# The MLP of a two-layer transformer block takes two units of 128 tokens at once, with the first product in rounded halves

## What was changed

Units are taken in pairs. In an odd iteration, once the second unit of a pair has its normalised and transposed rows, the first product runs for both units (256 columns), by `mm3`: the rows' rounded part is a copy by ScalarE, the rest a subtraction by VectorE, and w1 is cut once per layer. Its eleven blocks go through the two banks in six pieces (gates g01, g23, g4 with the tail, then a01, a23, a4). In the next even iteration the second product runs for both units, f32 as before, one bank for each unit. x1 of both units is copied into x2 by a DMA, so that x2 is added in place. The Gelu results go into `hid` itself; buffers of attention are shared (`pT` in `prob`, `row_invT` in `oT`) to make room. The last step of a unit comes one iteration later, and the loop has one more iteration at its end.

```diff
-            for i in range(UNITS, UNITS + 3):
+            for i in range(UNITS, UNITS + 4):
                 body(Unit(i // 2, i % 2, i))
...
+        def pairs(i):
+
+            n = i.low // 2
+            return (Chunk(i.k - 1, n - 1) if i.c == 1 and 1 <= n < UNITS // 2 + 1 else None,
+                    Chunk(i.k - 2, n - 2) if i.c == 0 and 2 <= n < UNITS // 2 + 2 else None)
...
+            def turned_h(m):
+
+                act.wait_ge(mlp_pe.sem, mlp_pe.at("ht", m))
...
+                    ins = act.activation(hT_f[:, c, :], mlp_bank[1][:, c * P:(c + 1) * P], ACT.Identity,
+                                         bias=offset[:, c:c + 1], scale=gain[:, c:c + 1])
+                ins.then_inc(mlp_act.done("hf"), 1)
...
+                copy(halved(hT[:, 0, :, m.parity, :]), hT_f).then_inc(mlp_act.done("hh"), 1)
...
+            def gated(p, step, b, blocks):
+
+                bias = b1_cols(pair_layer(p))
+                dve.wait_ge(hid_pe.sem, hid_pe.at(step, p))
+                dve.wait_ge(hid_act.sem, hid_act.at("g4", p))
+                for n, j in enumerate(blocks):
+                    ins = dve.scalar_tensor_tensor(hid[:, j, :], b[:, n * 2 * P:(n + 1) * 2 * P],
+                                                   bias[:, j:j + 1], hid[:, j, :], ALU.add, ALU.mult)
+                ins.then_inc(hid_dve.done(step), 1)
...
+            def low_h(m):
+
+                dve.wait_ge(mlp_act.sem, mlp_act.at("hh", m))
+                dve.tensor_tensor(halved(hT[:, 1, :, m.parity, :]), hT_f, hT[:, 0, :, m.parity, :], ALU.subtract)\
+                   .then_inc(mlp_dve.done("hl"), 1)
...
-            def hidden(m, b, at, first, count):
-
-                for j in range(count):
+            def hidden(p, step, b, blocks):
+
+                for n, j in enumerate(blocks):
                     for c in range(DC):
-                        ins = mm(b[:, (at + j) * P:(at + j + 1) * P], w1_s[:, c, (first + j) * P:(first + j + 1) * P],
-                                 hT_n[:, c, :], c == 0, c == DC - 1)
-                return ins
+                        ins = mm3(b[:, n * 2 * P:(n + 1) * 2 * P], w1_s[:, :, c, j * P:(j + 1) * P],
+                                  hT[:, :, c, :, :].rearrange("p a t i -> p a (t i)"), c == 0, c == DC - 1)
+                ins.then_inc(hid_pe.done(step), 1)
...
-                if m is not None:
-                    first_gates(m)
-                if m is not None:
-                    hidden(m, mlp_bank[1], 0, 0, 4).then_inc(mlp_pe.done("a0"), 1)
+                if first is not None:
...
+                    pe.wait_ge(mlp_dve.sem, mlp_dve.at("hl", m))
...
+                    hidden(first, "g01", mlp_bank[0], (GATE0, GATE0 + 1))
+                    pe.wait_ge(mlp_act.sem, mlp_act.at("hf", m))
+                    hidden(first, "g23", mlp_bank[1], (GATE0 + 2, GATE0 + 3))
+                if second is not None:
+                    if m is not None:
+                        pe.wait_ge(mlp_act.sem, mlp_act.at("hf", m))
+                    mlp_out(second, 0, mlp_bank[1], 0, HC)
...
+                if first is not None:
+                    pe.wait_ge(hid_act.sem, hid_act.at("g01", first))
+                    hidden(first, "g4", mlp_bank[0], (GATE0 + 4, HC - 1))
...
+                if first is not None:
+                    pe.wait_ge(hid_act.sem, hid_act.at("g23", first))
+                    hidden(first, "a01", mlp_bank[1], (0, 1))
...
+                if first is not None:
+                    pe.wait_ge(hid_dve.sem, hid_dve.at("tail", first))
+                    hidden(first, "a23", mlp_bank[0], (2, 3))
+                if second is not None:
+                    mlp_out(second, 1, mlp_bank[0], 3, HC)
...
+                if first is not None:
+                    pe.wait_ge(hid_dve.sem, hid_dve.at("a01", first))
+                    hidden(first, "a4", mlp_bank[1], (4,))
```

More of the change, by code:

```diff
@@ L406, in build @@
         QKV_CUT = {0: 0, NW: 1}
+        W1_CUT = {2: 0, NW + 2: 1}
+        W1_PARTS = ((slice(0, W1_BLOCKS * P),),
+                    (slice(0, HID), slice(HID - TAIL + TAIL_ROW, HID + TAIL_ROW), slice(GATE0 * P, W1_BLOCKS * P)))
         POOL_SETUP = 7
@@ L538, in body @@
                 mix, _, y = linear(i)
+                first, second = pairs(i)
                 if 2 <= i.low + 1 < NW:
@@ L588, in body @@
                     rows = row(w)
[L589 to L594, removed]
                     sp.wait_ge(s_stored, 16 * (w.number() + 1))
+                    if w.low > 0:
+                        sp.wait_ge(fin_dve.sem, fin_dve.at("out", w.back(1)))
                     sp.dma_start(s_in[:, :], s_d[rows, :]).then_inc(s_loaded, 16)
@@ L602, in body @@
                 if mix is not None:
+                    sp.wait_ge(mix_pool.sem, mix_pool.at("ksmear", mix))
+                    for top, end in SHIFTS:
+                        sp.dma_start(k_prev[top + 1:end + 1, :], k_carry[top:end, :]).then_inc(k_shifted, 16)
+                if mix is not None:
                     sp.wait_ge(mix_dve.sem, mix_dve.at("kadd", mix))
                     sp.dma_start(k_prev[0:1, :], k_carry[P - 1:P, :]).then_inc(k_shifted, 16)
-                if mlp_u is not None and mlp_u.low == NW - 1:
-                    sp.wait_ge(mlp_pe.sem, mlp_pe.at("ga", mlp_u))
-                    load_w1(1)
+                if first is not None:
+                    if first.back(1).exists():
+                        if pair_layer(first.back(1)) == 0:
+                            sp.wait_ge(x2_stored, 32 * first.number())
+                        else:
+                            sp.wait_ge(fin_dve.sem, fin_dve.at("u", window(fin)))
+                    sp.wait_ge(att_dve.sem, att_dve.at("x1", mlp_u))
+                    sp.dma_start(x2[:, :, :], x1[:, :, :]).then_inc(x1_kept, 16)
+                if fin is not None and i.c == 1:
+                    w = window(fin)
+                    sp.wait_ge(fin_dve.sem, fin_dve.at("out", w))
+                    sp.dma_start(out_f[row(w), :], x_in[:, :]).then_inc(out_stored, 16)
                 if proj is not None and proj.low == NW - 1:
@@ L614, in body @@
                     sp.wait_ge(att_dve.sem, att_dve.at("x1", a))
-                    for first, last in SHIFTS:
-                        sp.dma_start(x1_shift[first + 1:last + 1, p, :], x1[first:last, p, P:D])\
+                    for top, end in SHIFTS:
+                        sp.dma_start(x1_shift[top + 1:end + 1, p, :], x1[top:end, p, P:D])\
                           .then_inc(shifted[p], 16)
@@ L622, in body @@
                         sp.dma_start(x1_shift[0:1, 1 - p, :], last).then_inc(shifted[1 - p], 16)
[L623 to L626, removed]
+                if second is not None and pair_layer(second) == 0:
+                    for t in range(2):
+                        sp.wait_ge(out_dve.sem, out_dve.at(f"x{t}", second))
+                        sp.dma_start(x2_d[row(i.back(4 - t)), :], x2[:, t, :]).then_inc(x2_stored, 16)
+                if fin is not None and i.c == 0:
+                    w = window(fin)
+                    sp.wait_ge(fin_dve.sem, fin_dve.at("out", w))
+                    sp.dma_start(out_f[row(w), :], x_in[:, :]).then_inc(out_stored, 16)
+                if first is not None and first.low == NW // 2 - 1:
+                    sp.wait_ge(hid_pe.sem, hid_pe.at("a4", first))
+                    load_w1(1)
                 if att_u is not None and att_u.low == NW - 1:
@@ L629, in body @@
                     load_wo(1)
-                if mlp_u is not None and mlp_u.low == NW - 1:
-                    sp.wait_ge(mlp_pe.sem, mlp_pe.at("w2", mlp_u))
+                if second is not None and second.low == NW // 2 - 1:
+                    sp.wait_ge(out_pe.sem, out_pe.at("w1", second))
                     load_w2(1)
@@ L815, in turned @@
                 act.wait_ge(att_pe.sem, att_pe.at("t" + step, a))
[L816 to L824, removed]
+                h = STEP_HEADS[step][0]
@@ new lines, in turned @@
+                copy(prob[:, h:h + 3:2, :], b[:, :].rearrange("p (j i) -> p j i", j=2)).then_inc(att_act.done("t" + step), 1)
+            def turned_h(m):
+                act.wait_ge(mlp_pe.sem, mlp_pe.at("ht", m))
+                if m.low == 0:
+                    act.wait_ge(setup_dve.sem, setup_dve.at("mlp_cols", ONCE))
+                gain, offset = norm_cols(6 + 2 * layer(m)), norm_cols(7 + 2 * layer(m))
+                for c in range(DC):
+                    ins = act.activation(hT_f[:, c, :], mlp_bank[1][:, c * P:(c + 1) * P], ACT.Identity,
+                                         bias=offset[:, c:c + 1], scale=gain[:, c:c + 1])
+                ins.then_inc(mlp_act.done("hf"), 1)
+                if m.back(2).exists():
+                    act.wait_ge(hid_pe.sem, hid_pe.at("a4", Chunk(m.k - 2, m.low // 2 - 1)))
+                act.wait_ge(mlp_act.sem, mlp_act.at("hf", m))
+                copy(halved(hT[:, 0, :, m.parity, :]), hT_f).then_inc(mlp_act.done("hh"), 1)
```

(103 more changed lines are left out.)

199 lines of the change are left out of this document (104 added, 95 removed).

## The computation

```python
DIM, DEPTH, HEADS, DIM_HEAD, WINDOW = 256, 2, 8, 64, 128
HID = int(DIM * 4 * 2 / 3)                      # 682
def _layer(x, wqkv, qs, ksc, wo, lg, lb, w1, b1, w2, b2):
    ...
    x = x + o @ wo
    h = shift_token(x)
    mu = h.mean(-1, keepdims=True)
    var = h.var(-1, keepdims=True)
    h = (h - mu) / jnp.sqrt(var + 1e-05) * lg + lb
    h = h @ w1 + b1                             # 256 -> 1364: the first product
    a, g = jnp.split(h, 2, axis=-1)
    h = a * jax.nn.gelu(g, approximate=False)
    x = x + h @ w2 + b2                         # 682 -> 256: the second product
    return x
...
g = _silu(_L0_ffn_ref(xn, ...))                 # 2 layers over 4096 tokens
x = x + s * g
```

## The kernel as it stood

| what | before |
| --- | --- |
| time, median of 3 runs | 1915.78 us (1911.82 to 1915.8) |
| the profiled execution's own time | 1913.63 us |
| its span | 1911.9 us |
| TensorE (PE) busy | 1869.6 us, 98% |
| VectorE (DVE) busy | 1522.7 us, 80% |
| ScalarE (ACT) busy | 1210.9 us, 63% |
| GpSimd (POOL) busy | 969.2 us, 51% |
| chain of waits that ended last | PE 86%, issue 5%, DVE 5%, ACT 2% |
| granted TensorE clock | 9 tenths or more in all 40 slices |

### Profiler output for the unedited kernel

One profiled execution on the slowest core, in us unless ns is written; L12 is line 12 of the kernel. 1 busy time (PEld: TensorE's weight loads), 2 busy tenths in 40 slices (PEclk: granted clock), 3 DMA queues, 4 the chain that ended last, 5 costly groups with the idle time before them and its releaser, 6 DMA issues.

```text
span 1911.9 us, 47395 instructions
## 1 busy us (share of the span) xinstructions
PE 1869.6 (98%) x14922; PEld 1638.6 (86%) x14922; DVE 1522.7 (80%) x4570; ACT 1210.9 (63%) x2796; POOL 969.2 (51%) x941
## 2 busy tenths in 40 slices
PE   5899999999999999999999999999999999999998
PEld 3788888888888888888888888888888898888887
DVE  5887787887877877878877788878788887788875
ACT  3565666666656756656666567666666666666664
POOL 2554545645545545446455455454455554464552
PEclk9999999999999999999999999999999999999999
DMA  6011000010000100000211111110111111111100
GB/s 203 20 35 31 22 27 27 25 33 21 29 27 22 33 30 22 27 27 26 67 62 50 40 35 43 36 34 29 41 36 44 36 33 30 41 36 44 36 27 29
DMA packets 81410, 72.47 MB, mean 38 GB/s; under 512 B 13998, under 2 KB 74604, under 8 KB 81356
## 3 DMA queue, kind: packets, MB, share of 16 engines
q1 hardware_dynamic: 81356, 71.79, 12.3%
HBM read 42.38 MB, written 16.78 MB: 31 GB/s over the span
## 4 chain that ended last, share of the span: by engine, by line
PE 86%; issue 5%; DVE 5%; ACT 2%; POOL 1%; DMA 1%; SPq 0%; DVEq 0%; POOLq 0%; ACTq 0%
PE bank L1460 50%; PE bank L1465 19%; PE bank L1472 13%; PE bank L1507 3%; ACT xT L784 1%; DVE mix_work L1073 1%; DMA k_prev<-k_carry 0%; DVE prob L1014 0%; DVE mix_work L1312 0%; POOL small_h L660 0%; POOL small_y L660 0%; POOL k_carry L720 0%; DVE mix_work L1072 0%; DVE wqkv_s L1187 0%; DVE xh L1001 0%
## 5 line engine op out<-in xcount | busy, mean ns | idle before, releaser
L1460 PE MATMUL bank<-hT_n,w_s 128*128 128x128 f32 x2816 | 357.3, 279 | 2.8 <-ACT hT_n L881 0.9
L1460 PEld LDWEIGHTS bank<-hT_n,w_s 128*128 128x128 f32 x2816 | 333.7, 192 | 24.3 <-issue 11.1
L809 ACT ACTIVATE prob<-prob,row_min 128x256 f32<-128x256 f32 x512 | 257.4, 508 | 150.4 <-DVE row_min L1014 149.5
L1465 PE MATMUL bank<-wqkv_s,xT 128*128 128x512 f32 x1152 | 318.4, 412 | 3.8 <-DVE xT L1198 1.3
L1465 PEld LDWEIGHTS bank<-wqkv_s,xT 128*128 128x128 f32 x1152 | 206.7, 191 | 53.0 <-DVE wqkv_s L1187 3.0
L660 POOL TENSOR_TENSOR inv_norm<-sq_clip,half_neg 128x8 f32<-128x8 f32 x128 | 233.1, 1821 | 7.7 <-DVE sq_clip L1260 7.6
L710 POOL TENSOR_TENSOR rot_other<-raw,rot_t 128x256 f32<-128x256 f32 x256 | 184.4, 751 | 94.8 <-ACT raw L784 94.8
L1014 DVE CUSTOM_DVE_ANT_0 prob<-bank,table,inv_norm 128x256 f32<-128x256 f32 x512 | 226.5, 479 | 1.3 <-issue 0.9
L1460 PE MATMUL bank<-w_s,hid 128*128 128x256 f32 x768 | 200.0, 384 | 0.0
L660 POOL TENSOR_TENSOR small_y<-small_y,half_neg 128x1 f32<-128x1 f32 x32 | 17.9, 559 | 333.5 <-DVE small_y L1451 333.5
L1472 PE MATMUL bank<-table,prob 128*128 128x128 f32 x1280 | 183.0, 274 | 1.6 <-ACT pT L784 1.2
(11 more groups left out here) (179 smaller groups left out, 4099.9 us busy)
## 6 DMA issues: line engine op xcount, KB each, us to landing
k_prev<-k_carry SPq DMA_DIRECT2D x32, 224.0 KB, 2.5
x_s<-in_L_attn_x SPq DMA_DIRECT2D x32, 128.0 KB, 2.1
rot_s<-in_rotary SPq DMA_DIRECT2D x64, 64.0 KB, 2.0
rows_normalised<-xh SPq DMA_DIRECT2D x32, 128.0 KB, 1.7
y_n<-rows_normalised SPq DMA_DIRECT2D x32, 128.0 KB, 2.1
x_between_layers<-x SPq DMA_DIRECT2D x32, 128.0 KB, 1.7
s_between_passes<-s_out SPq DMA_DIRECT2D x32, 128.0 KB, 1.7
x_s<-x_between_layers SPq DMA_DIRECT2D x32, 128.0 KB, 2.1
```

The source lines that it names most:

```text
L809: ins = act.activation(prob[:, h, :], prob[:, h, :], ACT.Exp, bias=row_min[:, h:h + 1], scale=-1.0, accum_out=row_sum[:, h:h + 1])
L1460: return pe.matmul(out, lhsT, rhs, start=first, stop=last)
L1465: ins = pe.matmul(out, halved(left[:, a]), halved(right[:, b]), start=first and n == 0, stop=last and n == 2)
```

## Forecast, written ahead of the run

The prediction took TensorE, busy 98% of the span, to bound the kernel: 1916 us - 97 (first product) + 8 (w1 cutting, extra iteration) + 25 (waits) = 1852 us, 8 in 10 between 1815 and 1895; faster 0.87, same 0.04, slower 0.09.

## On the chip

Run time went up by 2.2%.

| what | before | after |
| --- | --- | --- |
| time, median | 1913.8 us (4 runs, 1910.11 to 1915.8) | 1957.38 us (4 runs, 1947.87 to 1958.54) |
| ratio to before, 95% interval | | 1.0216, 1.0197 to 1.0234 |
| the profiled execution's own time | 1913.63 us | 1958.54 us |
| its span | 1911.9 us | 1956.7 us |
| TensorE busy | 1869.6 us, 98% | 1826.3 us, 93% |

The change made the kernel 2.2% slower. TensorE's busy time fell by 43.3 us, and the span grew by 44.8 us: TensorE works less and stands still more.

A forecast was written before the change was run, and what follows sets the result against it.

The forecast's parts named there:

- The new subtraction was set equal to what gating saves: VectorE and ScalarE nearly even: half as many gating operations, of 256 columns, save something like what the new subtraction adds.
- Waits forecast at 0.8 us a pair, 25 us in all: Odd iterations: the first product waits for a longer chain and its six pieces hand two banks to and fro.
- The gain of 89 to 104 us on the first product: First product, 357.3 us before: 2112 records of 256 columns would take 253 to 268 us; gain taken as 97.
- the forecast 120 to 127 ns: First product: price of one new 256-column record, held to be the same as a record of the present f32 form.
- The tail: 8 us forecast: Given back: cutting w1 twice and one more iteration at the end with a second product by itself, some 8 us.
- The strongest way to the other side: VectorE sets the pace of odd iterations; five handovers cost 0.7 us each, 112 us, ending near 1939 us; slower overall: 0.09.
- The 27.05 of 30 us: VectorE's busy time in odd iterations of the kernel before, against 22.30 of 29.70 us in the even one.

## Looking back

### Why the prediction was wrong

**The main cause.** A gain was forecast (1852 us) and a loss came (1957.38 against 1913.8 us), because TensorE waits 83.8 us in all for two pieces of VectorE's work that the change put at the wrong moment: 50.6 us for the subtraction that makes the rounded rest of the rows, and 33.2 us behind the linear attention's decayed scores, which a moved sum delays. With the subtraction reading one operand from PSUM, and the moved sum put into an idle spot of the odd iteration, the same kernel took 1894.44 us against 1912.49 us, and 26.2 us of the waits were left: the change would then have been a gain of 0.9%. The first edit alone gave 1920.22 us and the second alone 1929.55 us. Some 8 us of each of these steps down from 1957.38 us come from a clock drop in the tail of the change's profile, which the other profiles do not have; in a pair of iterations of the second layer, where no clock differs, the edits took away 1.11 and 0.81 us alone and 1.94 us together.

**The new subtraction was set equal to what gating saves: this was the costly step.** The forecast held that half as many gating operations, of 256 columns, save about what the subtraction adds. Undisturbed that would have held: gating fell from 115.0 to 85.9 us of VectorE, 0.9 us a pair, and a pair's two subtractions come to 0.83 us at 0.415 each. They took 92.6 us, 2.9 us a pair. Nearly all took about 1.5 us each, because the subtraction has two operands in SBUF and begins while a GpSimd instruction runs: in odd iterations the 1.91 us subtraction on `mix_work`. All 63 that began so ended 0.28 or 0.29 us after GpSimd's instruction, and the one that began with GpSimd idle took 0.42 us. With one operand in PSUM, at the same place and beside the same GpSimd work, it took 0.42 us, and TensorE's wait fell from 1.61 to 0.51 us. Behind this stands a statement of the Trainium skill, page "SBUF — State Buffer", section "Who interferes with whom": a VectorE instruction with two SBUF inputs contends with a GpSimd instruction that reads SBUF, and one with at most one SBUF input, outside the two-port modes, does not. The trace agrees in both directions (1.54 and 0.42 us). It does not show beside every GpSimd instruction: a VectorE operation of 128x512 with both operands in SBUF (`mix_work` and `k_prev`) took 0.69 us beside GpSimd's 128x8 `inv_norm`, 30 times, and 0.69 us with GpSimd idle, twice; there the measurement decides.

**Waits forecast at 0.8 us a pair, 25 us in all.** They were looked for in the chain from transposition to product and in the hand-over of the two banks between six pieces. Within the product's pieces the trace shows no idle time of TensorE in the loop. The waits were 1.61 + 1.01 = 2.62 us a pair, and the second was not in the forecast at all: the diff also moves a sum and a small product (0.86 us of VectorE) from the end of the odd iteration to the head of the even one, in front of the decayed scores, behind which TensorE's next product waits. That move is in the diff as plainly as the product is; it was passed over as bookkeeping.

**The gain of 89 to 104 us on the first product: mis-sized.** The new record's price lay within the forecast 120 to 127 ns: 8.37 us for 66 records is 127 ns. What was wrong is what it was taken from. The forecast let the old record cost as much, but from start to start the 88 old records of a pair took 10.20 us, 116 ns each. And it subtracted the new time from the group's busy time before, 357.3 us, which is 11.2 us a pair and too much, since matmuls of neighbouring groups overlap and the ends of a group are counted into its busy time. The gain was 1.83 us a pair, 59 us in 32 pairs. The busy times of all TensorE groups before, added up, come to some 2146 us in a span of 1911.9 us, which shows the same thing at a glance. The Trainium skill, page "Perfetto Trace Analysis", opening note, calls matmul busy time a bad metric of how close a kernel is to the roofline, because matmuls are pipelined. That it also overstates what a group gives back, these traces show: 357.3 us busy against 32 x 10.20 = 326 us from start to start.

**Rounding and pairing.** With the pairing kept and the product in plain f32 the kernel took 1949.91 us. The first product costs 10.20 us a pair in single units, 9.90 us in f32 pairs and 8.37 us in rounded pairs: nearly all the saving is the rounding's, and in the second layer a wait of 1.61 us took all that the rounding saved back.

**The tail: 8 us forecast, 18.8 us measured.** The forecast meant the cutting of w1 and the extra iteration; the measured number is the tail alone, from the last attention scores to the end of the last product. With both edits, in a profile whose TensorE was granted the full clock for the first 21.6 us of the tail, it took 46.8 us against 36.2 us before, 10.7 us more; this is the extra iteration, in which the last pair's MLP has nothing beside it: TensorE waits 3.57 us for the rows' rest, and the 66 records take 10.98 us where a pair in the loop takes 8.37, at a granted clock of 0.82 over the last 31.6 us. The other 8 us are the clock: after the change, TensorE was granted 0.52 of its clock for 17.7 us, right after 4.11 us of which it was busy 1.70. One of the change's four runs took 1947.87 us at a mean granted clock of 0.995 where the others had 0.991, so this drop probably does not come every time; that run has no trace. Why it came is not settled: the kernel whose subtraction reads PSUM had the same idle time of 2.41 us at this place and no drop there.

**The strongest way to the other side** said that VectorE sets the pace of odd iterations, with five handovers of 0.7 us each and 1939 us in the end. The engine was right and the mechanism wrong: VectorE is not full. The 27.05 of 30 us that the forecast read as its load there belong to a window 2.6 us longer than the iteration; from scores to scores it was busy 24.45 of 27.40 us. With both edits it is busy 26.58 us in the odd iteration, as much as after the change (26.52 us), and that iteration takes 28.41 us, not 29.53.

**The account.** On the loop: 1.83 us of first product and 0.12 us of second saved a pair, 2.62 us of waits and 0.22 us of other work added, 0.89 us lost in a pair of the second layer and 0.60 us in one of the first. With the start of each layer that makes 24.4 us up to the last attention scores; the tail adds 18.8 us and the end after the last product 1.7 us, 44.8 us of span. Of the 105 us between the forecast and the measured time, the waits make some 59 us (83.8 against 25), the first product's gain 38 us (59 against 97) and the tail 11 us (18.8 against 8); together that is 108 us, of which about 6 us are counted twice, as waits and as tail. So the steps that failed are two: the waits, which turned the gain into a loss, and the size of the gain. With the avoidable waits gone, the 26.2 us left are what the forecast allowed, and 1894.44 us is still 42 us above it: that is the mis-sized gain and the tail.

### What to carry to other kernels

Price a new VectorE instruction by where its operands lie and what GpSimd does at that moment, not by its size: with both operands in SBUF it can last as long as a GpSimd instruction beside it (1.5 us in place of 0.42 here), and leaving one operand in PSUM is a cheap way out. When a tuned order is rewritten, list every instruction that moves, also the small ones outside the subject of the change, and ask what waits behind its new place. Take the time that an engine gives back from starts to starts in the timeline, not from a group's busy time.

### What had not been expected of the hardware

- The same VectorE subtraction of 128x256 took 0.42 us when GpSimd was idle at its start, 0.95 to 1.54 us with both operands in SBUF beside GpSimd's work on large tiles (128x512 and 128x1024), ending 0.28 us after it, and 0.42 us beside the same work with one operand in PSUM. The moved product of 128x16 took 0.18 us at the head of the even iteration and 0.72 us in the kernel with both edits, where it stands in the odd one and ended with a GpSimd instruction beside it (timeline):

```profile
1321.71 1.04 POOL L772 TENSOR_TENSOR k_dec<-mix_work,table 128x512 f32<-128x512 f32 x1
...
1322.06 0.72 DVE L1466 TENSOR_TENSOR q_eps<-qk_sum,head_eps 128x16 f32<-128x16 f32 x1
```

- A float32r product of 256 columns took 127 ns from start to start, where half of a 512-column one would be 117 ns (1.40 us for six): the short form loses 10 ns a record.
- TensorE's granted clock was 0.52 over 17.7 us in the tail of the change's profile, after 4.11 us in which it was busy 1.70. It stayed at 1.00 at this place in the kernels with one or both edits, or with f32 pairs, whose tails took 46.4 to 47.4 us; nearer the end it fell in all of them (0.82 over the last 31.6 us with both edits).
